# A dense layer with routed low-rank updates: two stacked low-rank products in place of three, and the bias added to x by GpSimd

## The chip, the cores and the metric

The kernel runs on one core of a Trainium2 chip. The metric is the device time of one execution in microseconds; lower is better.

## The reference, cut to what matters

x has 4 x 512 = 2048 tokens of 512 numbers. Four layers add to it in turn, each fed with a normalized x: experts chosen by the token's id, experts chosen by a router, an attention over a context, and the layer that the change touches:

```python
def _L1_ffn_ref(x, W_base, b_base, W_router, A_w, B_w):
    E, R, TOP_K = (8, 8, 2)
    SCALE = 16.0 / R
    y = jnp.einsum('bsd,od->bso', x, W_base) + b_base
    logits = jnp.einsum('bsd,ed->bse', x, W_router)
    topk_vals, topk_idx = jax.lax.top_k(logits, TOP_K)
    gates = jax.nn.softmax(topk_vals, axis=-1)
    h = jnp.einsum('bsd,erd->bser', x, A_w)
    expert_outs = jnp.einsum('bser,eor->bseo', h, B_w) * SCALE
    topk_outs = jnp.take_along_axis(expert_outs, topk_idx[..., None], axis=2)
    fused = jnp.sum(topk_outs * gates[..., None], axis=2)
    return y + fused
...
x = x + jnp.tanh(g_ffn[1]) * _L1_ffn_ref(_layernorm(x, axis=-1), ...)
```

So per token: a dense product with a bias, and 8 x 8 = 64 low-rank columns, of which the router keeps two groups of eight, weighted by their gates, which then go through a 64 x 512 matrix.

## The kernel before, in words

One program runs per engine, with semaphores between them. x stays on chip as xs, 16 tiles of 128 tokens. Float32 products are made of float32r halves: a value is rounded to its high half (ScalarE), the remainder is its low half (VectorE, or GpSimd for some weights), and TensorE adds three products, high by high, high by low and low by high (`three`, line 1376, whose matmul is line 1382).

**Passage to attention.** When the router's expert layer has used its weights, SyncE loads bws (64 rows of the low-rank matrix and one row of bias, line 471) and the first half of wraw, the dense, router and low-rank weights (472). ScalarE rounds bws (846) and wraw (849); VectorE fills constants (1271 to 1273), takes the low halves (1275, 1277) and only then adds the gathered expert rows to the first tiles of x (`query_stats`, 1209 and 1211), from which attention starts. GpSimd issues the gathers (548, 604).

**Attention** runs over 16 tiles. GpSimd adds its output to x (`add_attention`, 634).

**Dense stage.** Steps of it are threaded into the last ten sub-steps of attention by hand (`DENSE_AT`, line 59: steps -9 to -1), then steps 0 to 15 follow. Every engine has its own `step3(t)`, and its order is the order of work:

- VectorE: the low half of tile t's low-rank columns (`low3`, 1345), the result of tile t-1 (`result`, 1341), the statistics of tile t+9 (`statistics`, 971 and 973), the low half of tile t+7's transposes (1296), and in every fourth step the gate of the next four tiles (`gate3`, lines 1310 to 1335): top two of eight logits, softmax, and the masked low-rank columns `low`.
- GpSimd: per tile the inverse deviation (527, 529) and the shift (621).
- ScalarE: rounding of the low-rank columns (874), the normalized tile t+8 (`xf`, 895), rounding of the transposes of tile t+7 (868), and the router's copies (880, 886) and exponential (888).
- TensorE: the router's products for four tiles (in every fourth step), the transposes of low (1659) and of tile t+7 (1373), the 12 dense products of tile t+1, and the low-rank products of tile t (`low_rank3`, 1674). Low-rank operands have 65 rows: 64 columns and a row of ones for the bias.

An engine takes its instructions in order. SyncE stores each result (496).

Of the kernel before, what the change touches and what calls it, by code (L numbers as in the profile page):

```python
# [21 lines left out]
F32R = mybir.dt.float32r  # L22
BF16 = mybir.dt.bfloat16
I32 = mybir.dt.int32
ALU = mybir.AluOpType
# [3 lines left out]
P = 128  # L29
B, S, D = 4, 512, 512  # L30
TT = B * S // P
# [12 lines left out]
E3, R3 = 8, 8  # L44
LR = E3 * R3
# [10 lines left out]
G4 = 4  # L56
# [46 lines left out]
def program(nc, x, tok, ctx, ctxT, small, gw, w1T, b1, w2T, wall, bw, out):  # L103
    outer = ExitStack()
    with outer:
        def sb(stack, name, shape, dt=F32):
            return stack.enter_context(nc.sbuf_tensor(name, shape, dt))

        def sem(name):
            return outer.enter_context(nc.semaphore(name))  # L110

        bank = [outer.enter_context(nc.psum_tensor(f"bank{i}", [P, 512], F32)) for i in range(8)]
# [6 lines left out]
        xs = sb(outer, "xs", [P, TT * D])  # L119
# [12 lines left out]
        tg = sb(outer, "tg", [P, 4])  # L132
# [130 lines left out]
        bws = sb(first_part, "bws", [P, D])  # L263
# [7 lines left out]
        low = sb(first_part, "low", [P, 2 * G4 * P])  # L271
        lowT_hi = sb(first_part, "lowT_hi", [P, P], F32R)
        lowT_lo = sb(first_part, "lowT_lo", [P, P], F32R)
        res = sb(first_part, "res", [P, 2 * D])
# [55 lines left out]
            "s_max", "s_exp", "s_sum", "s_inv", "inv_done", "av_done", "x_added"))  # L330
        w_hi_done, w_lo_done, low_ones = map(sem, ("w_hi_done", "w_lo_done", "low_ones"))
        raT_psum, raT_ready, f_stats, f_rstd, shift_ready, xf_ready, fT_psum, fT_hi, fT_ready, ra_ready, lg_ready, d_ready, g_exp, low_ready, \
# [9 lines left out]
        def xtile(t):  # L342
            return xs[:, bass.ds(t * D, D)]

        def buf(tensor, b, n=D):
            return tensor[:, b * n:(b + 1) * n]

        def f32(ap):
            return ap.bitcast(F32)
# [51 lines left out]
        def _(sp):  # L401
# [68 lines left out]
            sp.wait_ge(w1_lo_done, NT2)  # L470
            sp.dma_start(bws[0:LR + 1, :], bw).then_inc(s_bw, 16)
            sp.dma_start(wraw[:, w_half(0)], wall[:, w_half(0)]).then_inc(s_wall[0], 16)
# [29 lines left out]
        def _(pool):  # L502
# [116 lines left out]
            def shift_of(j):  # L619

                return pool.tensor_scalar(shift[:, j:j + 1], mv[:, 2 * j:2 * j + 1], rstd[:, j:j + 1], -1.0, ALU.mult, ALU.mult)
# [30 lines left out]


            for t in range(TT):
                if t in (6, 10):
                    add_attention(TT - 2 + t // 10)
                j = t % G4
                inverse_deviation(slice(j, j + 1), f_stats, f_rstd, t + 1)
                pool.wait_ge(f_rstd, t + 1)
                shift_of(j).then_inc(shift_ready, 1)  # L660


        @engines.scalar
        def _(sc):
# [179 lines left out]

            sc.wait_ge(s_bw, 16)
            sc.activation(bw_hi[0:LR + 1, :], bws[0:LR + 1, :], copy).then_inc(w_hi_done, 1)
            def weights_hi(h):
# [22 lines left out]
            def lowT3(t):  # L870
                sc.wait_ge(lowT_psum, t + 1)
                if t:
                    sc.wait_ge(y3_ready, t)
                sc.activation(lowT_hi[0:LR, :], bank[4][0:LR, 0:P], copy).then_inc(lowT_hi_done, 1)

# [44 lines left out]
        def _(v):  # L920
# [349 lines left out]

            v.memset(f32(lowT_hi[LR:P, :]), 1.0).then_inc(low_ones, 1)
            v.memset(f32(lowT_lo[LR:P, :]), 0.0).then_inc(low_ones, 1)
            v.memset(low[:, :], 0.0).then_inc(low_ones, 1)
            v.wait_ge(w_hi_done, 1)
            v.tensor_tensor(bw_lo[0:LR + 1, :], bws[0:LR + 1, :], f32(bw_hi[0:LR + 1, :]), ALU.subtract).then_inc(w_lo_done, 1)
            v.wait_ge(w_hi_done, 2)
# [21 lines left out]
            def gate3(g):  # L1298
# [32 lines left out]
                for j in range(G4):  # L1331
                    ins = v.tensor_tensor(buf(low, g % 2 * G4 + j, P)[:, 0:LR].rearrange("p (e r) -> p e r", e=E3),
                                          columns[:, j, E3:].rearrange("p (e r) -> p e r", e=E3),
                                          gsel[:, j].unsqueeze(2).to_broadcast([P, E3, R3]), ALU.mult)
                ins.then_inc(low_ready, 1)

            def result(t):
                b = t % 2
                v.wait_ge(y3_ready, t + 1)
                v.wait_ge(res_stored[b], 16 * (t // 2) + 16)  # L1340
                v.scalar_tensor_tensor(buf(res, b), bank[5 + t % 3][:, :], tg[:, 3:4], xtile(t), ALU.mult, ALU.add).then_inc(res_ready, 1)

            def low3(t):
                v.wait_ge(lowT_hi_done, t + 1)
                v.tensor_tensor(lowT_lo[0:LR, :], bank[4][0:LR, 0:P], f32(lowT_hi[0:LR, :]), ALU.subtract).then_inc(lowT_ready, 1)

# [12 lines left out]

            v.wait_ge(low_ones, 3)  # L1360
            for u in range(10):
# [8 lines left out]
        def _(pe):  # L1370
# [299 lines left out]
            def low_rank3(t):  # L1670
                pe.wait_ge(lowT_ready, t + 1)
                y = bank[5 + t % 3][:, :]
                n = LR + 1
                three([(lowT_hi[0:n], lowT_lo[0:n], bw_hi[0:n], bw_lo[0:n])], y, False).then_inc(y3_ready, 1)

# [18 lines left out]

            pe.wait_ge(w_lo_done, 3)
            pe.wait_ge(low_ones, 3)
            for u in range(10):
# [46 lines left out]
```

## Time and profile before

| what | us |
|---|---|
| median of three runs | 744.96 (744.94 to 745.24) |
| profiled execution, its own time | 744.9 |
| its span, first to last instruction | 743.1 |
| TensorE busy | 630.2 (85%) |
| VectorE busy | 506.8 (68%) |
| ScalarE busy | 421.0 (57%) |
| GpSimd busy | 335.3 (45%) |
| mean granted TensorE clock | 0.949 |

The span is the profiled execution from its first to its last instruction; 1.8 us of that execution's time lie around it. PE is TensorE's matmul, PEld its weight load, DVE VectorE, ACT ScalarE, POOL GpSimd, SP SyncE; a q behind a name is that engine's sequencer. Matmuls are pipelined, so the distance between two starts is what one costs in a row. In a timeline, brackets tell how long the engine was idle ahead of the instruction and who ended that.

### The profile page before, as it was taken

How to read it: one execution, taken by the hardware profiler on the slowest of the kernel's cores; microseconds unless marked ns; L12 is line 12 of the kernel's file. 1: busy time of each engine (PE TensorE's matmuls, PEld its weight loads, DVE VectorE, ACT ScalarE, POOL GpSimd, SP SyncE). 2: the span in 40 equal slices, each digit the busy share in tenths (PEclk: the TensorE clock that was granted, in tenths of full speed). 3: DMA queues.
4: the chain of work that ended last, by engine and by line, in shares of the span. 5: the costliest groups of instructions: out<-in, count | busy, mean ns of one | idle time of the engine just before them, and what ended most of it. 6: DMA issues, size and time to landing. Idle time of an engine off the chain costs nothing.

```text
span 743.1 us, 16672 instructions
## 1 busy us (share of the span) xinstructions
PE 630.2 (85%) x4871; PEld 483.5 (65%) x4872; DVE 506.8 (68%) x981; ACT 421.0 (57%) x886; POOL 335.3 (45%) x396
## 2 busy tenths in 40 slices
PE   2499999947546999999999945999899999878997
PEld 2388888835345787778787832666666666656775
DVE  8545544416784888888888857778777788765653
ACT  4133333313665778787878734777777777743310
POOL 4422222038347777776777624445353441232200
PEclk9999999977856999999999995999999999999999
DMA  6156666539593323232332234354443432000112
GB/s 228 56 163 219 204 222 204 190 61 139 122 366 114 111 88 113 90 108 91 107 99 99 90 118 118 68 105 74 96 81 88 85 84 57 2 1 30 56 58 85
DMA packets 34719, 83.44 MB, mean 112 GB/s; under 512 B 4413, under 2 KB 4413, under 8 KB 33918
## 3 DMA queue, kind: packets, MB, share of 16 engines
q1 hardware_dynamic: 23518, 55.24, 22.0%
q0 software_dynamic: 11168, 27.79, 17.7%
q8 instruction: 16, 0.26, 0.1%
q14 instruction: 17, 0.14, 0.1%
HBM read 59.43 MB, written 23.59 MB: 112 GB/s over the span
## 4 chain that ended last, share of the span: by engine, by line
PE 53%; DVE 14%; DMA 11%; POOL 10%; issue 8%; ACT 2%; DVEq 1%; ACTq 0%; SPq 0%; POOLq 0%
PE bank L1382 39%; DMA xs<-y_dram,row 9%; POOL xs L548 6%; PE bank L1534 4%; PE bank L1373 4%; DVE negm L1227 2%; DVE pT L1234 2%; PE bank L1557 2%; PE bank L1588 1%; POOL rstd L529 1%; POOL id L385 1%; PE bank L1508 1%; PE bank L1571 1%; DVE hT_lo L1175 1%; DVE st L971 1%
## 5 line engine op out<-in xcount | busy, mean ns | idle before, releaser
L588 POOL TENSOR_TENSOR w_lo<-w,w_hi 128x352 fp32r<-128x352 f32 x117 | 107.3, 945 | 50.2 <-ACT w_hi L756 50.1
L819 ACT ACTIVATE prob<-bank,negm 128x512 f32<-128x512 f32 x128 | 87.0, 687 | 42.6 <-DVE negm L1227 40.1
L1227 DVE TENSOR_REDUCE negm<-bank 128x1 f32<-128x512 f32 x128 | 81.7, 680 | 6.2 <-PE bank L1557 5.0
L1557 PE MATMUL bank<-kraw,xq 64*128 64x512 f32 x256 | 73.7, 649 | 13.4 <-ACT xq L807 13.4
L548 POOL DMA_INDIRECT xs<-y_dram,row x42 | 66.6, 1585 | 33.6 <-DMA y_dram<-ysb 23.1
L756 ACT ACTIVATE w_hi<-w 128x704 fp32r x78 | 61.8, 793 | 34.6 <-PE bank L1382 28.6
L527 POOL TENSOR_SCALAR ve<-mv 128x1 f32<-128x1 f32 x51 | 10.0, 195 | 143.0 <-DVE mv L1222 86.4
L1571 PEld LDWEIGHTS bank<-ident,prob 64*128 64x128 f32 x1024 | 38.7, 141 | 47.0 <-issue 47.0
L1588 PEld LDWEIGHTS bank<-pT,vraw 128*64 128x64 f32 x1024 | 56.7, 138 | 12.2 <-issue 12.1
L1588 PE MATMUL bank<-pT,vraw 128*64 128x128 f32 x1024 | 62.7, 276 | 0.0
L1571 PE MATMUL bank<-ident,prob 64*128 64x64 f32 x1024 | 46.5, 231 | 14.8 <-DVE pT L1234 13.2
L532 POOL DMA_INDIRECT xg<-x_in,tab x19 | 21.7, 1144 | 75.4 <-DVE xn L976 71.9
L1382 PE MATMUL bank<-w_hi,x2T_hi 128*128 128x352 f32 x156 | 54.4, 349 | 1.4 <-DVE x2T_lo L1151 1.4
L1234 DVE COPY pT<-bank 128x512 f32<-128x512 f32 x64 | 43.7, 683 | 16.1 <-PE bank L1571 16.1
L1162 DVE TENSOR_TENSOR w_lo<-w,w_hi 128x512 fp32r<-128x512 f32 x78 | 50.1, 680 | 1.3 <-ACT w_hi L762 1.3
L1382 PE MATMUL bank<-w_hi,x2T_lo 128*128 128x352 f32 x156 | 50.8, 326 | 0.0
L1382 PE MATMUL bank<-w_lo,x2T_hi 128*128 128x352 f32 x156 | 50.8, 326 | 0.0
L1157 DVE TENSOR_TENSOR w_lo<-w,w_hi 128x352 fp32r<-128x352 f32 x39 | 46.6, 1196 | 3.1 <-ACT w_hi L756 3.1
L762 ACT ACTIVATE w_hi<-w 128x512 fp32r x78 | 46.7, 624 | 1.9
L532 POOL DMA_INDIRECT xg<-xn_dram,tab x39 | 42.0, 1076 | 10.5 <-DVE grow L1146 4.8
L1028 DVE TENSOR_TENSOR aT_lo<-bank,aT_hi 128x512 fp32r<-128x512 f32 x19 | 13.1, 692 | 47.1 <-ACT aT_hi L688 47.1
L1151 DVE TENSOR_TENSOR x2T_lo<-bank,x2T_hi 128x512 fp32r<-128x512 f32 x39 | 27.0, 692 | 25.6 <-ACT x2T_hi L766 25.6
(242 smaller groups left out, 1681.5 us busy)
## 6 DMA issues: line engine op xcount, KB each, us to landing
y_dram<-ysb SPq DMA_DIRECT2D x58, 256.0 KB, 2.1
w<-w1T_in SPq DMA_DIRECT2D x8, 704.0 KB, 4.4
craw<-ctxT_in SPq DMA_DIRECT2D x4, 1024.0 KB, 7.9
xs<-x_in SPq DMA_DIRECT2D x8, 512.0 KB, 5.0
xn_dram<-xn SPq DMA_DIRECT2D x4, 1024.0 KB, 5.0
kraw<-ctx_in SPq DMA_DIRECT2D x16, 256.0 KB, 2.6
vraw<-ctxT_in SPq DMA_DIRECT2D x16, 256.0 KB, 2.7
out<-res SPq DMA_DIRECT2D x16, 256.0 KB, 2.0
```

The source lines that it names most:

```text
L532: pool.indirect_dma_start(out=buf(xg, b), out_offset=None, in_=src, in_offset=bass.IndirectOffsetOnAxis(ap=table[:, i:i + 1], axis=0)).the ...
L548: pool.indirect_dma_start(out=xs[:, t * D:(t + 1) * D], out_offset=None, in_=y_dram, in_offset=bass.IndirectOffsetOnAxis(ap=row, axis=0), ...
L588: pool.tensor_tensor(buf(w1_lo, i, H2), first_weights(e, i), f32(buf(w1_hi, i, H2)), ALU.subtract).then_inc(w1_lo_pool, 1)
L756: sc.activation(w1_hi[:, i * H2:(i + 2) * H2], first_weights(e, i, 2), copy).then_inc(w1_hi_done, 1)
L819: sc.activation(prob[:, j * S:(j + 1) * S], score_bank(u, r), ACT.Exp, bias=negm[:, j:j + 1], accum_out=esum[:, i:i + 1]).then_inc(s_exp, 1)
L1162: v.tensor_tensor(buf(w2_lo, i), second_weights(e, i), f32(buf(w2_hi, i)), ALU.subtract).then_inc(w2_lo_done, 1)
L1227: v.tensor_reduce(negm[:, m % RING:m % RING + 1], score_bank(u, r), X, ALU.max, negate=True).then_inc(s_max, 1)
L1234: v.tensor_copy(pT_half(u, 1), bank[5][:, :]).then_inc(pT_ready[1], 1)
L1382: ins = pe.matmul(dst, a, b, start=start and n == 1, stop=stop and n == 3 * len(pairs))
L1557: pe.matmul(score_bank(u, r), xq[head(r), t.b * D + i * P:t.b * D + (i + 1) * P], kraw[head(r), t.b * D:(t.b + 1) * D], start=True, stop=T ...
L1571: ins = pe.transpose(bank[4 + h][:, (r * KT + i) * DH:(r * KT + i + 1) * DH], prob[head(h), p:p + P], ident[head(h), head(h)])
L1588: ins = pe.matmul(bank[6 + t.b][head(r), q * P:(q + 1) * P], vraw[:, v:v + DH], pT_of(u, r, i), start=i == 0, stop=i == KT - 1)
```

## The change

The low-rank columns are written twice into low, side by side, so that their transpose fills 128 rows. ScalarE rounds all 128 rows into one tile lowT; VectorE replaces the lower 64 by the remainder. The high half of the matrix is loaded into both halves of bws, the low half of the lower rows is zero, and two products of 128 rows, lowT with bw_hi and lowT with bw_lo, take the place of three of 65. The bias leaves the products: it is loaded as a row sent to 128 partitions, multiplied by the layer's gate factor once, and added by GpSimd to each tile of x, once the tile has been normalized; the result then waits for that addition.

```diff
         low = sb(first_part, "low", [P, 2 * G4 * P])
-        lowT_hi = sb(first_part, "lowT_hi", [P, P], F32R)
-        lowT_lo = sb(first_part, "lowT_lo", [P, P], F32R)
+        lowT = sb(first_part, "lowT", [P, P], F32R)
+        bias = sb(first_part, "bias", [P, D])
...
             sp.wait_ge(w1_lo_done, NT2)
-            sp.dma_start(bws[0:LR + 1, :], bw).then_inc(s_bw, 16)
+            for h in range(2):
+                sp.dma_start(bws[h * LR:(h + 1) * LR, :], bw[0:LR, :]).then_inc(s_bw, 16)
+            sp.dma_start(bias[:, :], bw[LR:LR + 1, :].to_broadcast([P, D])).then_inc(s_bw, 16)
             sp.dma_start(wraw[:, w_half(0)], wall[:, w_half(0)]).then_inc(s_wall[0], 16)
...
+            def add_bias(t):
+
+                pool.wait_ge(xf_ready, t + 1)
+                x_t = xs[:, t * D:(t + 1) * D]
+                pool.tensor_tensor(x_t, x_t, bias[:, :], ALU.add).then_inc(x_biased, 1)
+
+            pool.wait_ge(s_bw, 48)
+            step(pool.tensor_scalar(bias[:, :], bias[:, :], tg[:, 3:4], None, ALU.mult))
             for t in range(TT):
                 if t in (6, 10):
                     add_attention(TT - 2 + t // 10)
...
                 shift_of(j).then_inc(shift_ready, 1)
+                if t >= 2:
+                    add_bias(t - 2)
+            add_bias(TT - 2)
+            add_bias(TT - 1)
...
-            sc.wait_ge(s_bw, 16)
-            sc.activation(bw_hi[0:LR + 1, :], bws[0:LR + 1, :], copy).then_inc(w_hi_done, 1)
+            sc.wait_ge(s_bw, 48)
+            sc.activation(bw_hi[:, :], bws[:, :], copy).then_inc(w_hi_done, 1)
...
-                sc.activation(lowT_hi[0:LR, :], bank[4][0:LR, 0:P], copy).then_inc(lowT_hi_done, 1)
+                sc.activation(lowT[:, :], bank[4][:, 0:P], copy).then_inc(lowT_hi_done, 1)
...
-            v.memset(f32(lowT_hi[LR:P, :]), 1.0).then_inc(low_ones, 1)
-            v.memset(f32(lowT_lo[LR:P, :]), 0.0).then_inc(low_ones, 1)
-            v.memset(low[:, :], 0.0).then_inc(low_ones, 1)
+            v.memset(f32(bw_lo[LR:P, :]), 0.0).then_inc(w_lo_done, 1)
             v.wait_ge(w_hi_done, 1)
-            v.tensor_tensor(bw_lo[0:LR + 1, :], bws[0:LR + 1, :], f32(bw_hi[0:LR + 1, :]), ALU.subtract).then_inc(w_lo_done, 1)
+            v.tensor_tensor(bw_lo[0:LR, :], bws[0:LR, :], f32(bw_hi[0:LR, :]), ALU.subtract).then_inc(w_lo_done, 1)
...
                 for j in range(G4):
-                    ins = v.tensor_tensor(buf(low, g % 2 * G4 + j, P)[:, 0:LR].rearrange("p (e r) -> p e r", e=E3),
-                                          columns[:, j, E3:].rearrange("p (e r) -> p e r", e=E3),
-                                          gsel[:, j].unsqueeze(2).to_broadcast([P, E3, R3]), ALU.mult)
+                    ins = v.tensor_tensor(buf(low, g % 2 * G4 + j, P).rearrange("p (h e r) -> p h e r", h=2, e=E3),
+                                          columns[:, j, E3:].rearrange("p (e r) -> p e r", e=E3).unsqueeze(1).to_broadcast([P, 2, E3, R3]),
+                                          gsel[:, j].unsqueeze(2).unsqueeze(1).to_broadcast([P, 2, E3, R3]), ALU.mult)
...
                 v.wait_ge(res_stored[b], 16 * (t // 2) + 16)
+                v.wait_ge(x_biased, t + 1)
...
-                v.tensor_tensor(lowT_lo[0:LR, :], bank[4][0:LR, 0:P], f32(lowT_hi[0:LR, :]), ALU.subtract).then_inc(lowT_ready, 1)
+                v.tensor_tensor(lowT[LR:P, :], bank[4][LR:P, 0:P], f32(lowT[LR:P, :]), ALU.subtract).then_inc(lowT_ready, 1)
...
                 y = bank[5 + t % 3][:, :]
-                n = LR + 1
-                three([(lowT_hi[0:n], lowT_lo[0:n], bw_hi[0:n], bw_lo[0:n])], y, False).then_inc(y3_ready, 1)
+                pe.matmul(y, lowT[:, :], bw_hi[:, :], start=False, stop=False)
+                pe.matmul(y, lowT[:, :], bw_lo[:, :], start=False, stop=True).then_inc(y3_ready, 1)
```

## Rows read from the trace of the kernel before

**Rows 1.** The chain that ended last: shares of the span by engine.
```profile
PE 53%; DVE 14%; DMA 11%; POOL 10%; issue 8%; ACT 2%; DVEq 1%; ACTq 0%; SPq 0%; POOLq 0%
```

**Rows 2.** The chain in order of time, passage to attention: start us, us, what.
```profile
439.40 0.41 SPq L471
...
439.87 3.98 DMA wraw<-wall_in
...
443.87 1.19 ACT w_hi L849
...
445.08 1.38 DVE w_lo L1277
```

**Rows 3.** Timeline, start of the dense stage: start us, us, engine, instruction, idle before.
```profile
642.20 0.19 POOL L527 TENSOR_SCALAR ve<-mv 128x1 f32<-128x1 f32 x1 [7.04 <-DVE mv L973]
...
652.25 0.19 POOL L527 TENSOR_SCALAR ve<-mv 128x1 f32<-128x1 f32 x1 [0.33 <-DVE mv L973]
...
653.48 0.81 ACT L895 ACTIVATE xf<-xs,shift,rstd 128x512 f32<-128x512 f32 x1 [0.22 <-POOL shift L621]
...
654.84 0.66 DVE L1296 TENSOR_TENSOR xfT_lo<-bank,xfT_hi 128x512 fp32r<-128x512 f32 x1
...
655.55 0.45 PE L1382 MATMUL bank<-xfT_hi,w_hi 128*72 128x512 f32 x1 [2.07 <-DVE xfT_lo L1296]
```

**Rows 4.** Timeline, the second and the third gate.
```profile
683.96 0.26 POOL L621 TENSOR_SCALAR shift<-mv,rstd 128x1 f32<-128x1 f32 x1
...
684.32 0.19 DVE L1313 TENSOR_TENSOR t<-t 128x32 f32<-128x32 f32 x1
...
703.89 0.26 POOL L621 TENSOR_SCALAR shift<-mv,rstd 128x1 f32<-128x1 f32 x1
...
705.39 0.80 ACT L895 ACTIVATE xf<-xs,shift,rstd 128x512 f32<-128x512 f32 x1
...
708.27 0.50 PE L1382 MATMUL bank<-bw_hi,lowT_hi 65*128 65x512 f32 x1 [0.36 <-DVE lowT_lo L1345]
```

**Rows 5.** Windows: length, busy PE, PEld, DVE, ACT, POOL, PEclk, DMA, GB/s.
```profile
652.00:656.00 4.00, 1.72 (x18) 1.14 (x15) 2.72 (x6) 2.56 (x4) 1.81 (x6) 1.00 0.00 0
...
668.00:672.00 4.00, 1.46 (x8) 0.74 (x7) 2.57 (x7) 1.53 (x3) 2.54 (x7) 0.96 0.00 0
672.00:676.00 4.00, 4.00 (x12) 2.31 (x13) 0.00 (x0) 0.00 (x0) 0.68 (x1) 0.62 0.00 0
...
720.00:730.00 10.00, 10.00 (x46) 7.96 (x45) 6.69 (x29) 1.32 (x5) 0.00 (x0) 1.00 0.19 72
```

**Rows 6.** Timeline of TensorE, end of tile 1's products: 128 rows, then 65 rows.
```profile
679.26 0.39 PE L1382 MATMUL bank<-w_hi,xfT_lo 128*128 128x512 f32 x1
...
679.50 0.40 PE L1382 MATMUL bank<-bw_hi,lowT_hi 65*128 65x512 f32 x1
...
679.73 0.40 PE L1382 MATMUL bank<-bw_lo,lowT_hi 65*128 65x512 f32 x1
```

**Rows 7.** DMA issues of the whole span: count, KB each, median us to landing.
```profile
w<-w1T_in SPq DMA_DIRECT2D x8, 704.0 KB, 4.4
...
kraw<-ctx_in SPq DMA_DIRECT2D x16, 256.0 KB, 2.6
```

**Rows 8.** Timeline, GpSimd's addition of the attention output to x.
```profile
671.42 1.26 POOL L634 TENSOR_TENSOR xs<-xs,av 128x512 f32<-128x512 f32 x1
```

**Rows 9.** Groups by line and form: count, busy us, mean ns, idle before.
```profile
L1332 DVE TENSOR_TENSOR low<-lg,t 128x64 f32<-128x64 f32 x16 | 2.5, 220 | 0.1
...
L1105 DVE TENSOR_TENSOR key<-scr,m 128x128 f32<-128x128 f32 x2 | 0.6, 292 | 0.1
```

**Rows 10.** Timeline, earlier stages: VectorE beside GpSimd.
```profile
8.80 6.19 POOL L377 TENSOR_TENSOR c_lo<-craw,c_hi 128x2048 fp32r<-128x2048 f32 x1 [6.03 <-ACT c_hi L671]
...
10.51 4.56 DVE L952 TENSOR_TENSOR from_e<-iota,r_t 128x57 f32<-128x57 f32 x1
...
213.86 5.97 DVE L966 TENSOR_TENSOR part<-iota,rpart 128x1024 fp32r<-128x1024 f32 x3 [0.63 <-DMA xn_dram<-xn]
```

## Prediction of the changed kernel's time

> **What bounds the kernel now.** I read the chain of work that ended last first: TensorE holds 53% of it, VectorE 14%, and GpSimd and the DMAs 21% together [rows 1]. The change touches two stretches of that chain, so I read each in the timeline.
>
> The first is the passage from the expert layer to attention. There the chain runs SyncE's issue of bws, then wraw, then ScalarE's rounding of wraw, then VectorE's remainder w_lo [rows 2]; x and the queries of attention come behind it. A transfer put ahead of wraw is on the chain.
>
> The second is the dense stage, from 641 us to the end. It falls into three parts. Until the first router product (655.55), one tile's statistics go VectorE, GpSimd (ve, rstd, shift), ScalarE (xf), and around again [rows 3]. From there to 709.8 TensorE works, but the gate of each group of four tiles (some 20 small VectorE operations) stands in VectorE's queue ahead of the low-rank remainder of the next tile, and TensorE waits for it: 0.36 us at the third gate [rows 4]. Behind that gate TensorE is busy without a gap, as from 720 to 730 [rows 5], up to the last tile.
>
> About 0.2%, or 1.5 us, is what a measurement of this kernel can tell from no change.
>
> **The products.** Per tile one of 15 matmuls of 512 columns goes. Two neighbours of the low-rank three start 0.23 us apart, and so does the last dense product, of 128 rows, ahead of them [rows 6]; so 128 rows in place of 65 cost nothing. Not all 16 count. Tile 0's product is followed by TensorE's wait for the second router's input; those of tiles 2 and 6 lie beside the gate on which TensorE then waits. 13 x 0.233 = **-3.0 us**. Bounds: 0 and 16 x 0.233 = -3.7.
>
> **The transfers.** Ahead of wraw there was one issue; now there are three (two halves of bws, one bias row sent to 128 partitions). From the issue of bws to that of wraw 0.47 us pass [rows 2], so two more are 0.94 us. They also add bytes: 512 KB instead of 130 KB, so 382 KB more in the same queue. Between a landing at 2.6 us for 256 KB and 4.4 us for 704 KB lie 4.0 us per MB [rows 7], which gives 1.5 us. The two overlap. I take the middle, **+1.2**, with ends 0.9 and 2.0 (half of wraw's 3.98 on top, if the gathers of y that start there share the engines badly). The Trainium skill, "DMA: Bandwidth & Descriptors", section "Anatomy of one DMA", puts the variable part at the bytes over 436 GB/s; by that the extra bytes take an estimated 0.9 us, the issues would decide, and the sum would be 0.3 us lower. ScalarE now waits for three transfers before it rounds bws; the bias is issued 0.47 us ahead of wraw and is less than half as large, so the rounding lies beside wraw's transfer; without that cover it would cost at most the 1.19 us of wraw's own rounding [rows 2]. VectorE's three fills that go and the one that comes lie in front of its wait for ScalarE's rounding, so they are worth nothing.
>
> **GpSimd's queue.** Bias times the gate factor, once, goes ahead of tile 0's statistics. No row has this operation: it lies between 0.2 us (one element) and 1.3 (a 128x512 addition [rows 8]); GpSimd idles 7.04 us there [rows 3], so zero. The 16 additions have the form of the attention addition, 1.26 us [rows 8]. That of tile t stands behind tile t+2's shift and ahead of tile t+3's statistics. Where those come late enough, it is hidden. At one place they don't: tile 4's ve starts at 652.25, 0.33 us after tile 3's shift. Tile 1's addition now sits between them, so tile 4's shift is 1.26 + 0.1 - 0.33 = about 1.1 us later (with the handovers rounded up). ScalarE waits for it already (0.22 us in front of xf at 653.48), and behind xf in its queue stands the rounding of tile 3's transposes, for which VectorE's remainder at 654.84 and the router at 655.55 wait [rows 3]. **+1.1**, ends 0 and 1.3. Tile 5's follows with the same lateness and is caught up. The new waits (GpSimd for xf, VectorE's result for the bias) are met long before; behind GpSimd's last one nothing stands.
>
> **VectorE's low.** Four operations per gate grow from 64 to 128 elements: 292 against 220 ns for such sizes [rows 9], 4 x 0.07 = 0.29 us. The gates of groups 0, 1 and 2 are on the chain, that of group 3 is hidden. 3 x 0.29 = **+0.9**, ends 0.6 and 1.2.
>
> **The additions beside the gate.** This is the largest term. A VectorE operation of 57 elements took 4.56 us, as a GpSimd operation on two SBUF tensors ran beside it; it ended 0.08 us behind GpSimd's end at 14.99 [rows 10]. Three VectorE operations of 1024 elements took 5.97 us beside a row of GpSimd's, where the 1.1 ns an element of rows 9 make three times 1.2 [rows 9, 10]: the two engines take turns, one instruction each, and neither gets in while the other's runs. Most gate operations read two SBUF tensors. Statistics, remainders and results read one, or take the other from PSUM; I count them as not held. At the second gate tile 11's shift ends at 684.22, and an addition follows it; VectorE's fourth operation, which reads two tensors, starts at 684.32 [rows 4]. It would be held to 685.5, **1.15 us**. The first gate lies the same way: **1.15**. At the third, tile 15's shift ends at 704.15, and behind it three additions stand (tiles 13, 14, 15). The first holds the gate 1.15, the second, after one VectorE operation in between, another 1.15. The third must wait for xf of tile 15, which stands behind ScalarE's exponential of this gate and so moves with it (705.39 before [rows 4]); it meets the last third of the gate, about 1.0. Together **3.3**. Sum **+5.6**, ends 0 and 6.5.
>
> **The clock.** In 668 to 672 TensorE was busy 1.46 of 4 us, and the granted clock then fell to 0.62 over 672 to 676, which is 1.5 us lost [rows 5]: most of that stretch at 1.2 GHz, the rest at 2.4. In 652 to 656 it was busy 1.72 of 4 us and kept 1.00. At the third gate TensorE's wait grows from 0.36 to 0.36 + 3.3 + 0.3 + 0.2 = 4.2 us, longer than any in this stage now. I take one further slow stretch there, **+1.5**; ends 0 and 4.5 (three).
>
> **Sum:** -3.0 + 1.2 + 1.1 + 0.9 + 5.6 + 1.5 = +7.3. The profiled execution took 744.9 us (a span of 743.1, and 1.8 around it), the median of the runs is 744.96. I round to **752.0**.
>
> **Rivals.** (a) The clock stays up at the third gate: +5.8, 750.7. For it: at 652 to 656 it stayed up too. (b) The clock falls at more than one of the longer waits: before the first router, where the wait grows from 2.07 to 3.2 us, and at the second gate, from about the third's 0.36 to 2.1. With two more stretches +10.3, 755.2. Against it: a wait of 2.07 us let it stand [rows 3]. The Trainium skill, "TensorE: Matmul & The Clock Gate", Part 1, says that the half rate is the default state, and that sustained work releases it and idleness brings it back; by that rule each longer wait speaks for this case. The trace agrees at 672, and not at 655. (c) GpSimd's additions don't hold the gate, because each gate operation is so short that it slips between GpSimd's reads: the terms of 5.6 and 1.5 go, +0.2, 745.1, no change. What decides is whether the second SBUF operand of a 32-element operation is served during a 512-element addition. Against it: 57 elements were not served for 4.4 us [rows 10]. (d) In addition tile 1's addition delays nothing and wraw's landing is set by the gathers beside it: -3.0 + 0.9 = -2.1, 742.8. (e) The bias row goes out over one of the 16 DMA engines: at a sixteenth of the rate of rows 7 its 256 KB take 17 us, ScalarE waits for them, some +13 on top, 765. No broadcast transfer is in this trace; its 128 rows of 2 KB speak against.
>
> **Chances.** The forecast 0.45, (a) 0.20, (b) 0.17, (c) 0.10, (d) 0.05, (e) 0.03. The first three share the hold and lie between 748 and 757 with the ends of their other terms (transfers 0.9 to 2.0, GpSimd 0 to 1.3, fewer or more tiles' products). The range from 747.0 to 756.5 takes these in and leaves (c), (d) and (e) out, 0.18. Slower is the forecast, (a), (b), (e) and a small part of (c): 0.86; no change 0.09; faster 0.05.
>
> **What would show it.** Right: in the changed profile gate operations of one in the third gate last over 1 us each while an addition on GpSimd runs, and TensorE's longest wait of the stage is for the low-rank remainder of tile 7; wraw lands 0.9 to 2.0 us later behind the first bws issue; tile 4's xf waits about 1.3 us for GpSimd; products start at the same pitch, 14 a tile; the granted clock is low in one more stretch. Wrong: gate operations of 0.19 us beside a running addition (then (c)), an attention stage that starts no later, or a ScalarE wait of many microseconds on the bws transfers (then (e)).

## The result and the profile after

The changed kernel took **758.23 us** (median of four executions, 756.12 to 760.55), against 745.1 for the kernel before beside it: a ratio of 1.0177, with a 95% interval of 1.0153 to 1.0201. The forecast was 752.0 and its range ended at 756.5. The sign was right, the size fell short by 6.2 us.

The profiled execution took 756.12 us, its span is 754.4. Five marks cut both spans into the same stretches. Each mark is the start of one instruction in the timeline: SyncE's first issue of bws, the first sum of x in the attention stage, xf of tile 0 and of tile 9 in the dense stage, and the end of the span.

| stretch, us | before | after | difference | forecast |
|---|---|---|---|---|
| start to the first issue of bws | 439.40 | 439.05 | -0.35 | 0 |
| issue of bws to the first sum of x | 6.97 | 10.64 | **+3.67** | +1.2 |
| first sum to xf of tile 0 | 198.17 | 198.25 | +0.08 | 0 |
| xf of tile 0 to xf of tile 9 | 32.11 | 34.61 | **+2.50** | +6.1, with the next row |
| xf of tile 9 to the end | 66.45 | 71.85 | **+5.40** | |

Each row compares one execution of either kernel. The row from xf of tile 0 to xf of tile 9 also goes with where TensorE's clock was low in that execution: g1, further down, is the kernel before with another order at its gates, and has 34.67 us there, with a granted clock of 0.66 in 652 to 656 and 0.50 in 672 to 676. So this row's +2.50 can't be put down to the change as it stands.

**The passage.** Timeline of the changed kernel, start us, us, engine, line, instruction, idle before in brackets; it answers to [rows 2]:

```profile
439.05 1.19 SPq L472 DMA_DIRECT2D bws<-bw_in  x2
440.29 0.58 SPq L473 DMA_DIRECT2D bias<-bw_in  x1
440.91 0.43 SPq L474 DMA_DIRECT2D wraw<-wall_in  x1
...
445.74 0.63 ACT L860 ACTIVATE bw_hi<-bws 128x512 fp32r<-128x512 f32 x1 [11.36 <-DMA bias<-bw_in]
...
447.19 1.18 ACT L863 ACTIVATE w_hi<-wraw 128x1168 fp32r<-128x1168 f32 x1 [0.82 <-DMA wraw<-wall_in]
...
449.69 0.68 DVE L1223 TENSOR_TENSOR xs<-xs,yt 128x512 f32<-128x512 f32 x1
```

wraw is issued 1.86 us behind the first issue, where it was 0.47, and takes 6.26 us to land, where it took 3.98. The 1.39 and the 2.28 us make up the 3.67. The landing is the chain's number (start us, us, what):

```profile
440.91 6.26 DMA wraw<-wall_in
```

The bias lands 5.4 us after its issue. DMA issues of the changed kernel (count, KB each, median us to landing):

```profile
kraw<-ctx_in SPq DMA_DIRECT2D x16, 256.0 KB, 2.7
...
bias<-bw_in SPq DMA_DIRECT2D x1, 256.0 KB, 5.4
```

**The start of the dense stage** came out at the forecast's numbers (the clock had a part in that, see below): tile 4's xf waits 1.21 us for GpSimd, and the router comes 12.11 us behind tile 0's xf, where it came 11.01 [rows 3]. Timeline:

```profile
657.58 0.27 POOL L623 TENSOR_SCALAR shift<-mv,rstd 128x1 f32<-128x1 f32 x1
657.80 1.27 POOL L660 TENSOR_TENSOR xs<-xs,bias 128x512 f32<-128x512 f32 x1
657.88 0.82 ACT L909 ACTIVATE xf<-xs,shift,rstd 128x512 f32<-128x512 f32 x1 [1.21 <-POOL shift L623]
...
660.05 0.46 PE L1394 MATMUL bank<-xfT_hi,w_hi 128*72 128x512 f32 x1 [1.41 <-DVE xfT_lo L1308]
```

**The gates.** Timeline of the third gate; it answers to [rows 4]:

```profile
711.73 2.53 POOL L660 TENSOR_TENSOR xs<-xs,bias 128x512 f32<-128x512 f32 x2
...
711.86 1.20 DVE L1325 TENSOR_TENSOR t<-t 128x32 f32<-128x32 f32 x1
...
713.10 1.20 DVE L1329 SCALAR_TENSOR_TENSOR t<-t,lg 128x32 f32<-128x32 f32 x1
...
715.90 1.26 POOL L660 TENSOR_TENSOR xs<-xs,bias 128x512 f32<-128x512 f32 x1 [1.65 <-ACT xf L909]
715.94 1.25 DVE L1336 TENSOR_SCALAR t<-t 128x4 f32<-128x4 f32 x1
...
719.37 0.80 PE L1685 MATMUL bank<-bw_hi,lowT 128*128 128x512 f32 x1 [4.24 <-DVE lowT L1358]
```

Three operations that took 0.17 to 0.19 us take 1.20 to 1.25. Each starts just behind an addition of GpSimd and ends about when the addition does. TensorE waits 4.24 us for the low half of tile 7's columns, where it waited 0.36. Tile 3's wait is 2.50 us (0.35 before), tile 11's 0.47 (none before). Windows of the changed kernel show the clock beside that wait (columns as in [rows 5]):

```profile
712.00:716.00 4.00, 3.13 (x16) 2.25 (x13) 3.69 (x11) 1.25 (x4) 2.35 (x3) 1.00 0.00 0
716.00:720.00 4.00, 0.63 (x2) 0.54 (x3) 3.77 (x11) 0.31 (x1) 1.16 (x1) 0.85 0.00 0
720.00:724.00 4.00, 4.00 (x17) 3.32 (x16) 2.43 (x5) 0.88 (x2) 0.00 (x0) 0.72 0.35 131
```

TensorE was busy 0.63 of 4 us, and the granted clock then was 0.72 in a stretch in which it never paused (0.50, the lower of its two levels, from 719.37 to 721.00).

### The profile page after: what moved, and what is told of

It reads as the page before. It is cut to its first block, busy times and chain, and to the rows that moved or that the text cites. A ratio compares the mean times of both kernels' runs of the same rounds, so it can differ in the third digit from the quotient of the medians.

```text
span 754.4 us, 16656 instructions
## 1 busy us (share of the span) xinstructions
PE 630.0 (84%) x4855; PEld 482.5 (64%) x4856; DVE 514.7 (68%) x979; ACT 421.1 (56%) x886; POOL 355.9 (47%) x413
## 4 chain that ended last, share of the span: by engine, by line
PE 50%; DVE 15%; DMA 12%; POOL 10%; issue 9%; ACT 3%; DVEq 1%; SPq 0%; ACTq 0%; POOLq 0%
PE bank L1394 35%; DMA xs<-y_dram,row 9%; POOL xs L550 6%; PE bank L1546 4%; PE bank L1385 4%; DVE negm L1241 2%; DVE pT L1248 2%; POOL rstd L531 1%; PE bank L1569 1%; PE bank L1600 1%; POOL id L385 1%; PE bank L1520 1%; PE bank L1583 1%; DVE hT_lo L1189 1%; DMA wraw<-wall_in 1%
## 5 line engine op out<-in xcount | busy, mean ns | idle before, releaser
L1042 DVE TENSOR_TENSOR aT_lo<-bank,aT_hi 128x512 fp32r<-128x512 f32 x19 | 13.1, 692 | 47.1 <-ACT aT_hi L702 47.1
```

## The experiments

All twelve in one table. The passage is from SyncE's first issue of these weights to the first sum of x, the end stretch from xf of tile 9 to the end; both are from the one profiled execution, as are TensorE's waits before the low-rank products of tiles 3, 7 and 11 (a dash is under 0.25 us). The ratio to the kernel before has its 95% interval.

| run | median us | ratio | passage | end stretch | waits |
|---|---|---|---|---|---|
| before | 745.1 | 1 | 6.97 | 66.45 | 0.35, 0.36, - |
| changed | 758.23 | 1.0177 (1.0153 to 1.0201) | 10.64 | 71.85 | 2.50, 4.24, 0.47 |
| e1_bias_behind | 755.11 | 1.0131 (1.0104 to 1.0158) | 7.65 | 73.12 | 2.50, 4.23, 0.50 |
| e2_bias_rows | 757.94 | 1.0177 (1.0150 to 1.0204) | 9.13 | 73.39 | 2.53, 4.24, 0.51 |
| e3_gate_free | 748.72 | 1.0052 (1.0036 to 1.0068) | 11.29 | 66.38 | 1.52, 1.14, 0.50 |
| e4_no_bias | 746.88 | 1.0024 (1.0004 to 1.0043) | 7.69 | 66.32 | 1.50, 1.14, 0.49 |
| f1_combined | 745.08 | 1.0010 (0.9988 to 1.0031) | 7.69 | 66.35 | 1.50, 1.14, 0.49 |
| f2_adds_alone | 755.67 | 1.0162 (1.0105 to 1.0220) | 8.61 | 72.12 | 1.36, 3.46, - |
| f3_gate_copy | 745.07 | 0.9998 (0.9976 to 1.0020) | 7.78 | 66.26 | -, -, - |
| g1_before_gate_copy | 744.49 | 1.0011 (0.9985 to 1.0038) | 7.77 | 66.15 | -, -, - |
| f5_best | 743.35 | **0.9959 (0.9940 to 0.9977)** | 6.36 | 64.29 | -, -, - |
| g3_before_best | 744.41 | 0.9976 (0.9952 to 0.9999) | 6.30 | 66.41 | -, -, - |
| h1_scalar_form | 753.75, one run | | 10.81 | 69.70 | 1.93, 2.42, 0.50 |
| h2_quarters | 758.37, one run | | 10.81 | 71.89 | 2.19, 2.97, 0.47 |

The runs come from more than one session; medians of the kernel before lay between 744.72 and 745.55 beside them, so the ratios are compared, not the microseconds.

### The bias moved behind the weights

```diff
-            sp.dma_start(bias[:, :], bw[LR:LR + 1, :].to_broadcast([P, D])).then_inc(s_bw, 16)
             sp.dma_start(wraw[:, w_half(0)], wall[:, w_half(0)]).then_inc(s_wall[0], 16)
             sp.wait_ge(x_sum, 2)
             sp.dma_start(wraw[:, w_half(1)], wall[:, w_half(1)]).then_inc(s_wall[1], 16)
+            sp.dma_start(bias[:, :], bw[LR:LR + 1, :].to_broadcast([P, D])).then_inc(s_tok, 16)
...
```

> The bias transfer alone moves: it is issued behind the second half of the low-rank weights (wraw), with a count of its own that only GpSimd's multiplication waits for. Theory: the bias row is what delays the start of the attention stage in the changed kernel, by its own issue (0.58 us) and by what it takes from the first half of wraw (landing 6.26 us instead of 3.98): the first sum of the attention stage comes about 2.0 to 2.6 us earlier than in the changed kernel (446.4 to 447.7 us instead of 449.7), the second issue of the low-rank rows (about 0.5 to 1.2 us) stays, the dense stage keeps its length, and the whole time is 0.9967 to 0.973 x ... in microseconds 1.9 to 2.7 under the changed kernel, near 755.9. Rival, the second transfer of the low-rank rows is the cost: the first sum stays at 449 us or later, and the time within 0.6 us of the changed kernel.

The passage fell by 2.99 us, a little more than expected, and the ratio by 0.0046 (3.4 us). Timeline of this run:

```profile
439.50 1.20 SPq L472 DMA_DIRECT2D bws<-bw_in  x2
440.75 0.58 SPq L473 DMA_DIRECT2D wraw<-wall_in  x1
...
447.15 0.69 DVE L1223 TENSOR_TENSOR xs<-xs,yt 128x512 f32<-128x512 f32 x1
```

So the bias transfer is worth 3.0 of the passage's 3.67 us; e4, without any, has the same passage (7.69). With two issues of bws, four profiles with the bias row in front of wraw show 10.64 to 11.29, and four with it gone or behind show 7.65 to 7.78. The 0.7 that stay would be the second issue of bws: wraw is issued 1.25 us behind the first, not 0.47. But g1, whose code in the passage is that of the kernel before, took 7.77 in it, so these 0.7 are within what one passage varies by, and stay open. The end stretch of this execution is 1.3 us longer than in the changed kernel, with the same waits: its granted clock was also low (0.58) from 696 to 700, behind the second gate, where the changed kernel's profile has 1.00.

### The bias as 128 rows in memory

```diff
-            sp.dma_start(bias[:, :], bw[LR:LR + 1, :].to_broadcast([P, D])).then_inc(s_bw, 16)
+            sp.dma_start(bias[:, :], bias_rows).then_inc(s_bw, 16)
...
```

> The bias comes as an array of 128 equal rows in memory instead of one row read 128 times; place in the queue, bytes and waits are the same. Theory: 128 reads of one row of memory are slow (256 KB took 5.4 us, key rows of the same 256 KB 2.6 us): the transfer lands in 2.6 to 3.2 us, wraw's first half in about 4.5, the first sum of the attention stage comes 1.3 to 1.9 us earlier than in the changed kernel, and the time is lower by as much. Rival, 256 KB more in this place cost so much in any form (the gathers of the attention stage move beside them): landing at 5 us or more, and the time within 0.4 us of the changed kernel.

DMA issues of this run, columns as above:

```profile
bias<-bias_rows_in SPq DMA_DIRECT2D x1, 256.0 KB, 3.0
```

The same bytes to the same place land in 3.0 us instead of 5.4, and the passage is 1.51 us shorter. So about half of the bias transfer's cost is that one row is read 128 times, as far as one passage of each tells. The whole time did not show it (758.0 against 758.2, where each interval is 2 us to either side), and in the profiled execution the attention stage and the end stretch were 1.4 and 1.5 us longer; the expectation on the time is neither met nor refuted.

### The additions away from the gates

```diff
-                if t >= 2:
-                    add_bias(t - 2)
-            add_bias(TT - 2)
-            add_bias(TT - 1)
+                for u in {9: (0, 1, 2), 10: (3,), 13: (4, 5, 6), 14: (7, 8)}.get(t, ()):
+                    add_bias(u)
+            pool.wait_ge(low_ready, 3)
+            for u in range(9, TT):
+                add_bias(u)
```

> GpSimd's 16 additions keep their size and number, and move out of the stretches in which VectorE computes a gate: tiles 0 to 2 behind tile 9's shift, 3 behind 10's, 4 to 6 behind 13's, 7 and 8 behind 14's, the others behind the third gate. Theory (the additions hold VectorE while both want the same port): the steps of the first three gates fall from 1.2 back to 0.2 us where an addition lay beside them, the waits of TensorE before the low-rank products fall from 2.50 and 4.24 us to what the kernel before had, the extra wait of 1.1 us for tile 4's shift goes; together 4.5 to 6.5 us under the changed kernel, near 752. The fourth gate may keep a hold of about 1 us. Rival, the holds are not what sets the end (the slower clock or the later bias row does): less than 1.5 us.

The ratio fell by 0.0125, 9.3 us, more than expected. The end stretch is 66.38 us, as with no additions at all (66.32 in e4): sixteen additions cost nothing in these places. The wait that was 4.24 us is 1.14, where the expectation had the kernel before's 0.36; the next run shows why:

```profile
714.75 0.50 PE L1686 MATMUL bank<-bw_hi,lowT 128*128 128x512 f32 x1 [1.14 <-DVE lowT L1359]
```

and in the windows of this run the clock behind it stays up, with TensorE busy 2.86 of 4 us before:

```profile
712.00:716.00 4.00, 2.86 (x15) 2.07 (x15) 3.70 (x14) 1.04 (x3) 1.55 (x2) 1.00 0.00 0
716.00:720.00 4.00, 4.00 (x19) 3.01 (x18) 1.72 (x4) 0.60 (x1) 4.00 (x4) 1.00 0.37 135
```

### The stacked products alone

```diff
-            sp.dma_start(bias[:, :], bw[LR:LR + 1, :].to_broadcast([P, D])).then_inc(s_bw, 16)
...
-            step(pool.tensor_scalar(bias[:, :], bias[:, :], tg[:, 3:4], None, ALU.mult))
...
-                    add_bias(t - 2)
...
-                v.wait_ge(x_biased, t + 1)
...
```

> The bias is left out of the computation (its transfer, its multiplication and the 16 additions); the stacked products stay: two of 128 rows for each tile instead of three of 64. Theory: it is left with what the products save (13 x 0.233 = 3.0 us), less the later copy of the low half (3 x 0.29 = 0.9 us) and less the second transfer of the low-rank rows (0.5 to 1.2 us): 0.5 to 2.0 us under the kernel before, 743 to 744.5. First rival, the slower clock comes from the shorter products themselves: the clock's slow stretches stay as in the changed kernel and the time is 745 to 747. Second rival, the saved products are worth nothing since other waits set the end of the stage: 746 to 747.5.

746.88, slower than the kernel before by 0.0004 to 0.0043. The theory of 743 to 744.5 fell, the second rival holds: the saved products are worth nothing. (The time lies in the first rival's range, too, but the granted clock was 1.00 from xf of tile 9 up to the last products, so that one falls.) The timeline of this run shows where they went:

```profile
687.59 0.26 ACT L881 ACTIVATE lowT<-bank 128x128 fp32r<-128x128 f32 x1
...
689.75 0.90 DVE L1337 TENSOR_TENSOR low<-lg,t 128x128 f32<-128x128 f32 x4
690.68 0.29 DVE L1350 TENSOR_TENSOR lowT<-bank,lowT 64x128 fp32r<-64x128 f32 x1
...
691.03 0.50 PE L1677 MATMUL bank<-bw_hi,lowT 128*128 128x512 f32 x1 [1.50 <-DVE lowT L1350]
```

Tile 3's low half (690.68) needs only ScalarE's rounding at 687.59. It stands behind the gate's last operation in VectorE's queue, and TensorE, done 1.50 us ahead of it, waits. The wait is 1.15 us longer than before. TensorE is done 3.80 us behind the first operation of the gate (685.73), where in the kernel before it took 4.55 (from 683.44), and the gate up to tile 3's low half takes 0.38 us longer, 0.27 of it in the wider low; the two make 1.13. At the second router of the stretch a wait of 0.55 us for x's low half is new, at tile 7 the wait grows from 0.36 to 1.14, at tile 11 from none to 0.49. Growth behind xf of tile 9: 1.15 + 0.55 + 0.78 + 0.49 = 2.97 us, against the 3.0 that were to be saved; the end stretch is 66.32 us, where it was 66.45.

### Both mended together

The edits of e1 and e3.

> Both mended parts together: the bias transfer behind the second half of the low-rank weights, and GpSimd's additions outside the gates' stretches. Theory: the two costs lie one behind the other and add up: first sum of the attention stage 7.6 to 7.8 us behind the first issue of the low-rank rows (10.64 in the changed kernel), dense stage 98 to 99.5 us from the first xf to the end of the span (106.5 in the changed kernel); whole time 745 to 746.5, within 0.2% of the kernel before. Rival, one of the two was only hidden behind the other: 748 or more.

The ratio is 1.0010, the passage 7.69, the dense stage 100.2 us, 0.7 over the expected band. The end stretch, 66.35, is as in e3; ahead of it the granted clock was 0.66 from 652.94 to 658.00 in this execution, where the profile of the kernel before has 1.00. The two costs were separate and add up. Without them the change is worth nothing either way.

### The other half of the change alone

```diff
+            sp.dma_start(bias[:, :], bw[LR:LR + 1, :].to_broadcast([P, D])).then_inc(s_bw, 16)
...
+                    add_bias(t - 2)
...
-            v.memset(f32(lowT_hi[LR:P, :]), 1.0).then_inc(low_ones, 1)
+            v.memset(f32(lowT_hi[LR:P, :]), 0.0).then_inc(low_ones, 1)
...
```

> The kernel before with one half of the change alone: three products of 65 rows stay (the row of ones is set to zero), and the bias is loaded as one row to 128 partitions and added to x by GpSimd in the places of the changed kernel. Theory: the additions and the bias row are the whole loss: passage +1.8 to +2.8 us, tile 4's shift +1.1, held gates +5 to +7; whole time 753.5 to 757. Rival, the holds cost only since the shorter products leave TensorE waiting on the gate: with the longer products TensorE's waits before the low-rank products of tiles 3 and 7 stay under 1.3 us each, and the time is 750.5 or less.

755.67, a ratio of 1.0162: nearly the whole loss comes with this half. Its timeline shows the holds with three products in place:

```profile
706.86 2.53 POOL L661 TENSOR_TENSOR xs<-xs,bias 128x512 f32<-128x512 f32 x2
706.99 1.20 DVE L1328 TENSOR_TENSOR t<-t 128x32 f32<-128x32 f32 x1
...
708.22 1.22 DVE L1332 SCALAR_TENSOR_TENSOR t<-t,lg 128x32 f32<-128x32 f32 x1
...
714.11 0.50 PE L1398 MATMUL bank<-bw_hi,lowT_hi 65*128 65x512 f32 x1 [3.46 <-DVE lowT_lo L1361]
```

The waits of tiles 3 and 7 are 1.36 and 3.46 us, 1.01 and 3.10 longer than in the kernel before; the rival had each under 1.3. The passage is 8.61, +1.64, a little under the expected band, by less than one passage varies.

### The gate's queue: first try

```diff
                 step(v.tensor_tensor(g2, inv, e, ALU.mult))
+                if behind >= 0:
+                    low3(behind)
...
```

Besides, `low_ready` counts tile by tile, and TensorE's transposes of x stand ahead of the transpose of the gate's first tile.

> The combined version, and in it VectorE's queue changed at each gate: the copy of tile 3's (7's, 11's) low half, which stands behind the gate, is put into the gate behind the step that waits for ScalarE's exponent; the gate releases each of its four low tiles by itself; TensorE's transposes of x stand ahead of the transpose of the gate's first low tile. Theory: the saved products were given to TensorE's waits of 1.5 and 1.1 us for that copy, which is late because it stands behind the gate: these two fall under 0.4 us, at most 0.6 of each comes back at the transpose of the next low tile, and the time falls 1.5 to 3.0 us under the combined version, to 742.5 to 744.5. Rival, another chain (router, statistics, x of the tile eight ahead) sets the pace of the stage: the time stays within 0.8 us of the combined version.

The theory fell: 0.9998, within the combined version's interval. The waits for the copy are gone, and others took their place:

```profile
691.69 0.75 DVE L1357 SCALAR_TENSOR_TENSOR res<-bank,tg,xs 128x512 f32<-128x512 f32 x1
...
692.49 0.50 PE L1397 MATMUL bank<-w_hi,xfT_hi 128*128 128x512 f32 x1 [1.06 <-DVE res L1357]
```

TensorE's next dense product needs a bank that tile 2's result frees, and that result, too, stood behind the gate. The same order in the kernel before:

> The same new order at the gates in the kernel before, with its three products. Theory: there TensorE's products nearly cover the gate (its waits for the copy are 0.35 and 0.36 us), so the order gives 0.3 to 0.9 us: 744.5 to 745.2, and stacked products are worth what lies between this run and the one before it, less the passage. Rival, the new order is worth as much with any products: 1.5 to 3 us under the kernel before.

744.49, a ratio of 1.0011 with an interval of 0.0027 to either side: no gain that can be measured: the 0.3 to 0.9 us that were expected are smaller than that interval, and the rival's 1.5 us or more lie outside it.

### The gate's queue: second try, and the weights first

The main lines of the edit, against the first try:

```diff
                 if behind >= 0:
                     low3(behind)
+                    result(behind - 1)
...
-            for h in range(2):
-                sp.dma_start(bws[h * LR:(h + 1) * LR, :], bw[0:LR, :]).then_inc(s_bw, 16)
             sp.dma_start(wraw[:, w_half(0)], wall[:, w_half(0)]).then_inc(s_wall[0], 16)
...
             sp.dma_start(wraw[:, w_half(1)], wall[:, w_half(1)]).then_inc(s_wall[1], 16)
+            for h in range(2):
+                sp.dma_start(bws[h * LR:(h + 1) * LR, :], bw[0:LR, :]).then_inc(s_bw, 16)
...
-                dense3(t + 1)
+                dense3(t + 1, (lambda: lowT3(t)) if late else None)
...
```

> The version with the new order at the gates, and three more moves: the first half of the low-rank weights goes first in SP's queue, and the rows of B, their rounding and their low half move into the attention stage; tile 2's (6's, 10's) result goes into the gate beside tile 3's copy; the transpose of the next low tile stands in the middle of the dense products. Theory: the wait only moved from the copy (1.50 us) to the result (1.06 us), both queued behind the gate on VectorE, so with both ahead the saved products show: from tile 9's xf to the end of the span 64 to 65.3 us (66.3 in the combined version), and the first sum of the attention stage 0.9 to 1.3 us earlier than there; 742 to 743.5, a ratio to the kernel before of 0.995 to 0.999. Rival: VectorE's work itself, not its order, is the bound near the gates; the wait moves again (to x's low half ahead of the router), and the stretch from tile 9 stays above 65.8.

> The same moves in the kernel before, with three products of 65 rows and the bias as their row of ones. Theory: TensorE hardly waits there, so from tile 9's xf to the end 65.6 to 66.2 us (66.45 in the kernel before), and the passage 0.5 to 0.9 us shorter; 743.5 to 744.5; the stacked products are then worth 0.7 to 1.5 us once the gate's queue is mended. Rival: no more than 0.3 us lie between this run and the one with stacked products in the stretch from tile 9 on; then they are worth nothing here.

This version is **faster than both kernels**: 743.35, a ratio of 0.9959. The end stretch is 64.29 us, 2.06 under the combined version, the passage 1.33 shorter than there. Timeline at the second gate:

```profile
688.49 0.29 DVE L1363 TENSOR_TENSOR lowT<-bank,lowT 64x128 fp32r<-64x128 f32 x1
688.82 0.75 DVE L1359 SCALAR_TENSOR_TENSOR res<-bank,tg,xs 128x512 f32<-128x512 f32 x1
688.84 0.50 PE L1694 MATMUL bank<-bw_hi,lowT 128*128 128x512 f32 x1
...
695.38 0.45 PE L1399 MATMUL bank<-xfT_hi,w_hi 128*72 128x512 f32 x1 [1.70 <-DVE xfT_lo L1310]
```

The products of tile 3 start with no wait of note in front; one wait has moved on to the router, as the rival said, but only one. In the kernel before the same moves give 0.9976, and the end stretch stays at 66.41. There the granted clock was 0.50 just ahead of that stretch and 0.93 in its first 1.2 us, so the stretch from xf of tile 10 is the better one to compare: 60.24 us here, 61.86 there. By these two profiles stacked products are worth some 1.6 us, once VectorE's queue no longer holds them. The times alone don't show it: the medians lie 1.06 us apart, and the intervals of the two ratios overlap.

### What of an addition holds VectorE

```diff
-                pool.tensor_tensor(x_t, x_t, bias[:, :], ALU.add).then_inc(x_biased, 1)
+                pool.tensor_scalar(x_t, x_t, tg[:, 3:4], None, ALU.mult).then_inc(x_biased, 1)
```

> The changed kernel, with each of GpSimd's 16 additions replaced by a product of x with one number for each partition, of the same 128x512 shape (the bias is left out of the sum and x is scaled instead). Theory, GpSimd holds VectorE by any instruction of this size on these buffers: gate steps of 1.1 to 1.5 us beside it, and the stretch from tile 9's xf to the end stays at 71 us or more. Rival, only the form with two tensor inputs holds VectorE: no gate step over 0.4 us, and the stretch 66 to 67.5 us.

and, in a run of its own, four additions of 128 columns in place of one of 512:

```diff
-                pool.tensor_tensor(x_t, x_t, bias[:, :], ALU.add).then_inc(x_biased, 1)
+                for i in range(KT):
+                    c = slice(i * P, (i + 1) * P)
+                    ins = pool.tensor_tensor(x_t[:, c], x_t[:, c], bias[:, c], ALU.add)
+                ins.then_inc(x_biased, 1)
```

> The changed kernel, with each addition in four instructions of 128 columns. Theory, a step of VectorE that meets an addition waits for the rest of that one instruction, whatever its own size: steps of the gate of 0.35 to 0.6 us, three to four times as many of them, so the hold in sum stays about the same and the stretch from tile 9's xf to the end is 70 to 73 us (71.9 in the changed kernel). Rival, a gap between two instructions of GpSimd lets VectorE's step through at once: 68 us or less.

Timelines at the third gate, first the scalar form, then the quarters:

```profile
710.93 4.67 POOL L660 TENSOR_SCALAR xs<-xs,tg 128x512 f32<-128x512 f32 x3
711.05 0.61 DVE L1325 TENSOR_TENSOR t<-t 128x32 f32<-128x32 f32 x1
```

```profile
714.66 5.03 POOL L662 TENSOR_TENSOR xs<-xs,bias 128x128 f32<-128x128 f32 x12
714.80 0.37 DVE L1328 TENSOR_TENSOR t<-t 128x32 f32<-128x32 f32 x1
715.20 0.38 DVE L1332 SCALAR_TENSOR_TENSOR t<-t,lg 128x32 f32<-128x32 f32 x1
```

Neither theory of h1 holds as it stood: the form with one tensor input takes longer (1.57 us an instruction), stretches gate operations to 0.35 to 0.62 us, and costs an end stretch of 69.70, between the two. In h2 nine operations of that gate take 0.34 to 0.50 us, as expected. The end stretch is as expected (71.89), but not for the reason given: TensorE's waits are 0.31 and 1.27 us shorter than in the changed kernel, so the hold in sum did fall, and the granted clock was low in more stretches of that execution: 0.82 and 0.76 in 696 to 704, where the changed kernel has 1.00, and 0.80 and 0.77 in 720 to 728. Both are one execution each.

## Why the forecast missed, step by step

- **The transfers: mis-sized.** The step gave +1.2, with ends of 0.9 and 2.0; it measured +3.67. What failed is "The two overlap": wraw went out 1.39 us later and then took 2.28 us longer to land, one behind the other. The bias transfer is 3.0 of it (e1, e4), and about half of that is the reading of one row 128 times (e2); the other half is its bytes and its issue, which no run tells apart, and the last 0.7 may be the second issue of bws or chance. The slow row was not among the costs; rival (e) had a slow broadcast in mind, but priced it at 13 us. The rule that the text took from the Trainium skill, "DMA: Bandwidth & Descriptors", section "Anatomy of one DMA", is stated there for transfers that GpSimd issues, and these went out from SyncE. By it the sum would have been 0.3 us lower still, and the measured 3.67 speaks against it here.
- **The products, -3.0, and the wider low, +0.9: the sum of the two measured about 0 where -2.1 was forecast.** The failed step is "Not all 16 count", which took three tiles out and left thirteen in. [Rows 4] had the wait of 0.36 us that speaks against it: where TensorE already waits for VectorE, a shorter product ahead of the wait only lengthens the wait. e4 has 2.97 us of longer waits. And the gate of group 3, "hidden" in the text, is hidden no more (0.49 us).
- **GpSimd's queue, +1.1: right.** e1 and f1 differ in the places of the additions alone, both with a granted clock of 1.00 up to the first router: it comes 12.02 and 11.02 us behind tile 0's xf. In the changed kernel's own profile the 1.10 us are no proof of it: its granted clock was 0.82, 0.50 and 0.83 from 648 to 660, and e3, with as low a clock there and no addition in the way, has the router at 12.12. Side by side the two causes did not add up.
- **The additions beside the gate, +5.6: right.** With three products (f2) the waits of tiles 3 and 7 grew by 1.01 and 3.10, and the gate ahead of tile 0's first use by about 1: 5.1, where 1.15, 3.3 and 1.15 were forecast. That third hold at the third gate came as forecast, yet on an operation that reads one tensor from SBUF, which the text had counted as not held. Rival (c), gate operations that slip through, is refuted by every row of 1.2 us above. The Trainium skill, "SBUF — State Buffer", section "Who interferes with whom", has VectorE and GpSimd share a pair of ports under an exclusive lock: an instruction of VectorE with two SBUF inputs contends with one of GpSimd that reads SBUF, and in a mode that uses both ports whoever issues first has the pair for the whole instruction. The holds of 1.20 us agree with that; the 0.61 us beside a 1.57 us instruction in h1 is no hold for a whole instruction. Whether the operation of 1.25 us ran in such a mode, no run here shows.
- **The clock, +1.5: right in place, and in the profiled execution in size.** Of the end stretch's 5.40 us, the waits of tiles 3 and 7 hold, against e3, 0.98 + 3.10; what is left, 1.3 to 1.4, falls with the clock of 0.85 and 0.72 from 716 to 724, and is gone in e3. The size is partly luck: in e2, with the same waits, the clock was 0.50 and 0.76 from 720 to 728, and the end stretch is 1.5 us longer. Rival (b), a low clock behind the other longer waits too, fell in the changed kernel's profile: behind the wait of 2.50 us at the second gate the clock was 1.00 up to 711, the low stretch of 648 to 660 lies ahead of the first router's wait and is in e4, without additions, as well (0.50 from 650.63 to 654.63), and that of 676 to 684 stands where [rows 5] has one. In e1 it came true at the second gate, as told above.
- **The rest of the miss.** The profiled execution is the shortest of the four: by it the kernels differ by 11.2 us, by the medians by 13.1. The longer ones left no profile; their mean granted clock is 0.946, 0.941 and 0.938, and which stretches were slow in them stays open. e1 and e2 show that 1.3 to 1.5 us more can lie in the clock of the end stretch alone.

At the profiled execution the miss is 4.1 us: about 2.5 of the transfers, 2.1 of the products and low, less 0.5 or so that the holds came out shorter. The ratios say nearly the same, each to some 2 us: e1's edit is worth 3.4 us where 1.2 were forecast, e3's 9.3 where 1.1 + 5.6 + 1.5 = 8.2 were, and with both made f1 is left at +0.7 where -2.1 was forecast.

## What to carry to other kernels

A saving on the busiest engine is worth nothing up to the next point where that engine already waits: look for waits, however short, between the saved work and the end, and mend what stands in the other engine's queue first. Work moved to an idle GpSimd was free here only where VectorE had no chain of short operations at that moment: the same 16 additions cost some 9 us or nothing, by where they stood. Ahead of a transfer on the path, count issues and slow sources, not bytes alone. And before a row of two profiles is explained, see how far it moves between executions by the clock alone.

## What was not expected of the hardware

One 2 KB row sent to 128 partitions took 5.4 us ahead of the weights (the changed kernel) and 4.2 behind them (e1); the same 256 KB from 128 rows took 3.0 ahead of them (e2). Two issues of 64 rows each kept SyncE 1.25 us until the next issue (e1), one of 65 rows 0.46 (f2). A 128x512 GpSimd operation with a tensor and a number per partition took 1.57 us (h1), with two tensors 1.28 (the changed kernel), and the slower one held VectorE's operations about half as long (0.61 against 1.20).
